# Edge counts and the first layer's MLP put into one stage of a graph network kernel

## The chip, the cores and the metric

The kernel runs on one core of a Trainium2 chip. Its engines are TensorE (PE in the profile; its weight loads have a row of their own, PEld), VectorE (DVE), ScalarE (ACT), GpSimd (POOL) and SyncE (SP, which only issues DMAs here). The metric is the device time of one execution in microseconds. Before the change it was 4397.59 us, the median of three runs (4393.01 to 4402.19).

## The reference, cut to what matters

Four graph layers follow each other on 1250 nodes of 512 features and 40000 edges; each adds its result to `x` and normalises the sum. The first layer is the one that the change touches:

```python
agg = segment_sum(edge_attr_96, dst, num_segments=1250)
h = relu(concat([x, agg]) @ W1 + b1)        # (512 + 96) -> 1024
h = relu(h @ W2 + b2)                       # 1024 -> 1024
y = h @ W3 + b3                             # 1024 -> 512
x = layernorm(x + layernorm(y) * gamma + beta)
```

The third layer needs, for every node, the mean of its neighbours' features. The kernel gets that as a product with a matrix of counts (how many edges go from node i to node j), which it builds from the edges early on and keeps in DRAM as `counts_d`.

## The kernel before, in words

Nodes are padded to 1280: ten tiles of 128 rows (`TILES`), or, where nodes stand in the free direction, three column pieces of 512, 512 and 256 (`CHUNKS`). Everything in the first layer is float32. One matmul of the MLP shows as two matmul records, the bfloat16 ones of the counts as one.

The program is a row of stages, each a `Block` in which all engines start together and at whose end they meet at a barrier. In order:

- `sort_edges` sorts the edges into 88 groups of 512 (`GROUPS`), by tile of the source node, and scatters their records to DRAM. It also sums the edge features for the first layer (`sums_t`).
- `count_edges` goes over the 88 groups. SP fetches the group's records two groups ahead (L464). POOL turns the source node of each of the four subtiles into a one-hot matrix `key_hot` of 128x128 (L499), with two buffers, so it may start group n when group n-2 has been counted. DVE makes three and ACT one of the four wide one-hot matrices `other_wide` of 128x1280 (L556; L514 and L520), each with one buffer, so that each waits for the same subtile of the group before. TensorE multiplies the two (12 bfloat16 matmuls a group, L539) into three banks of PSUM, in turn banks 0 to 2 and 4 to 6, and DVE adds the result to `counts` in SBUF (L566). The groups are worked off by `over_groups`: the first eight and the last four written out, the others in a hardware loop, on every engine. At the end SP writes `counts` (6.4 MB) to DRAM, and the block lasts until that has landed (`sp.wait_ge(counts_out, 16)`).
- `mlp_layer` then turns `x` (L650, 40 transposes), computes the hidden layers features first (L667, twice) and the output rows first (L813). All eight banks of PSUM are used in turn, and ACT and DVE empty them alternately. Between these four steps there is a barrier. POOL adds `beta` to `x` in the block of the output rows (L904), and DVE measures each row there (L709). `apply_norm` and `add_scaled` follow.

The MLP's weights (8.9 MB with `gamma` and `beta`) are loaded whole, on SP's queue, between the record fetches of groups 4 to 8 (L469).

What sets the order: the order of the code on each engine, and semaphores. No planner is at work. The bank use of the counts is

```python
ps = [k.psum[:, 4 * b:4 * b + 4, :] for b in range(2)]
```

of which the fourth bank of each (3 and 7) is never written, as 1280 columns fill two and a half banks.

Of the kernel before, what the change touches and what calls it, by code (L numbers as in the profile page):

```python
# [21 lines left out]
P = 128  # L22
# [3 lines left out]
COLS = TILES * P  # L26
# [24 lines left out]
FF = 256  # L51

# [372 lines left out]
def count_edges(k, loaded, loads):  # L425

    nc = k.nc  # L430
    with ExitStack() as ctx:
        def sb(name, shape, dt=F32):
            return ctx.enter_context(nc.sbuf_tensor(name, shape, dt))

        counts = sb("counts", [P, TILES * COLS])
        record = [sb(f"record{b}", [P, SUB, REC]) for b in range(SLOTS)]
        other_f = [sb(f"other_col{b}", [P, SUB]) for b in range(2)]
        key_hot = [sb(f"key_hot{b}", [P, SUB, P], BF16) for b in range(2)]
        other_hot = [sb(f"other_wide{t}", [P, COLS], BF16) for t in range(SUB)]
        minus_other = [sb(f"minus_other{b}", [P, 1]) for b in range(2)]  # L440
        distance = sb("distance", [P, COLS], F16)

        cleared = k.sem("cleared")
        rec_in = [k.sem(f"rec_in{b}") for b in range(SLOTS)]
        key_ready, other_float, other_ready = k.sem("key_ready"), k.sem("other_float"), k.sem("other_ready")
        negated, distanced, act_ready = k.sem("other_negated"), k.sem("other_distance"), k.sem("act_other_ready")
        tile_counted, group_added, counts_out = k.sem("tile_counted"), k.sem("group_added"), k.sem("counts_out")

        ps = [k.psum[:, 4 * b:4 * b + 4, :] for b in range(2)]
        with nc.Block() as block:  # L450
            @block.sync
            def _(sp):
                for b in range(SLOTS):
                    sp.wait_ge(k.scattered[b], EF // CHUNK // SLOTS * 16 * CHUNK)

                def fetch(near):
                    n = near(2)
                    if not n.exists():
                        return
                    if n.reaches(SLOTS):  # L460

                        sp.wait_ge(key_ready, n.g - SLOTS + 1)
                        sp.sem_inc(k.sp_ready, 1)
                    sp.dma_start(record[n.slot][:], k.records[bass.ds(n.g * GROUP, GROUP), :]  # L464
                                 .rearrange("(p t) c -> p t c", p=P)).then_inc(rec_in[n.slot], 16)
                    if n.fixed and SLOTS <= n.g < 2 * SLOTS + 2:

                        for out, in_ in loads[(n.g - SLOTS) * 2:(n.g - SLOTS) * 2 + 2]:
                            sp.dma_start(out, in_).then_inc(loaded, 16)  # L469

                over_groups(sp, fetch, 2, 0)
                sp.wait_ge(group_added, GROUPS)
                sp.dma_start(k.counts_d[:, :], counts[:]).then_inc(counts_out, 16)

                sp.wait_ge(counts_out, 16)

            @block.gpsimd
            def _(pool):
                nc.gpsimd.memset(counts[:], 0.0).then_inc(cleared, 1)

                def key_hots(near):
                    n = near(1)
                    if not n.exists():
                        return
                    pool.wait_ge(rec_in[n.slot], 16 * n.round + 16)
                    if n.reaches(2):

                        pool.wait_ge(tile_counted, (n.g - 1) * SUB)
                        pool.wait_ge(other_ready, (n.g - 1) * (SUB - 1))
                        pool.wait_ge(distanced, n.g - 1)  # L490
                    pool.sem_inc(k.pool_ready, 1)
                    nc.gpsimd.tensor_copy(other_f[n.two][:], record[n.slot][:, :, C_OTHER].bitcast(I32)
                                          ).then_inc(other_float, 1)
                    pool.wait_ge(other_float, n.g + 1)
                    pool.sem_inc(k.pool_ready, 1)
                    nc.gpsimd.tensor_scalar(minus_other[n.two][:], other_f[n.two][:, SUB - 1:SUB], -1.0, None, ALU.mult
                                            ).then_inc(negated, 1)
                    for t in range(SUB):
                        last = nc.gpsimd.tensor_scalar(key_hot[n.two][:, t], k.lane[:], record[n.slot][:, t, C_KEY:C_KEY + 1],  # L499
                                                       None, ALU.is_equal)  # L500
                    last.then_inc(key_ready, 1)

                over_groups(pool, key_hots, 1, 0)

            @block.scalar
            def _(act):
                def other(near):

                    n = near(0)
                    act.wait_ge(negated, n.g + 1)  # L510
                    if n.reaches(1):

                        act.wait_ge(act_ready, n.g)
# [1668 lines left out]
```

## Time and profile before

| | |
|---|---|
| median of 3 runs | 4397.59 us |
| the profiled execution's own time | 4401.06 us |
| its span | 4398.9 us |
| mean granted TensorE clock | 0.945 of full |
| first matmul of the counts | 644.8 us |
| last add of the counts ends | 972.1 us |
| first transpose of the MLP | 989.1 us |
| last matmul of the MLP | about 1304 us |
| first instruction of the first norm (L748) | 1306.2 us |

Times are microseconds from the start of the span. The metric's time of the profiled execution is 2.2 us above its span, and 3.5 us above the median of the runs. A granted clock of 1.00 is TensorE at 2.4 GHz, 0.50 is 1.2 GHz.

### The profile page before, as it was taken

What the parts mean: (1) busy time and instruction counts of PE and PEld (TensorE: products, weight loads), DVE (VectorE), ACT (ScalarE), POOL (GpSimd) and SP (SyncE); (2) the same over time, 40 slices, a digit from 0 to 9 for tenths busy, and PEclk for the clock granted to TensorE, in tenths of its full rate; (3) what the DMA queues carried; (4) which work ended last, traced back from release to release, by engine and by line L of the source; (5) the groups of instructions that cost most, each with busy time, mean ns of one, the idle gap of its engine ahead of it and who ended that gap; (6) DMA issues with size and microseconds to landing.
All of it is one profiled execution on the core that took longest, in us unless ns stands there. A gap on an engine that the chain in (4) does not pass through costs nothing. (4 is left out here: it accounts for less than half of the span.)

```text
span 4398.9 us, 65605 instructions
## 1 busy us (share of the span) xinstructions
PE 3744.3 (85%) x19500; PEld 2473.2 (56%) x19523; DVE 2399.2 (55%) x4277; ACT 1787.7 (41%) x3519; POOL 1967.7 (45%) x1967
## 2 busy tenths in 40 slices
PE   7999926659983899996999999994979998799984
PEld 4666612225532577774777777772445776357762
DVE  6444417861024599995888888874331344224345
ACT  1111017751001355554666666651112664126641
POOL 1888889970000466666999999950000000000001
PEclk9999969999996799998999999997999999899997
DMA  3222222010001466786555555533100100000000
GB/s 89 52 51 51 44 56 67 22 75 0 0 0 31 138 199 197 198 179 172 157 160 158 159 159 158 158 91 131 61 0 28 38 24 1 20 18 19 24 1 24
DMA packets 296551, 352.91 MB, mean 80 GB/s; under 512 B 127045, under 2 KB 234689, under 8 KB 296170
## 3 DMA queue, kind: packets, MB, share of 16 engines
q0 software_dynamic: 60928, 168.30, 14.7%
q1 hardware_dynamic: 217846, 164.89, 13.1%
q10 hardware_dynamic: 17652, 18.05, 1.2%
q8 instruction: 78, 1.28, 0.1%
q14 instruction: 47, 0.39, 0.0%
HBM read 299.49 MB, written 51.28 MB: 80 GB/s over the span
## 5 line engine op out<-in xcount | busy, mean ns | idle before, releaser
L300 PE MATMUL psum<-other_hot,attr_parts 125*96 125x512 bf16 (+1 forms) x2880 | 524.6, 345 | 44.6 <-DVE other_hot L364 44.6
L280 POOL DMA_INDIRECT records<-stage,index x320 | 441.5, 1380 | 179.8 <-issue 179.8
L1504 PEld LDWEIGHTS psum<-message,scaled 128*128 128x128 f32 x2112 | 402.4, 191 | 205.1 <-issue 169.0
L1504 PE MATMUL psum<-message,scaled 128*128 128x256 f32 x2112 | 514.1, 380 | 0.0
L1467 POOL TENSOR_SCALAR mhot<-lane,rec_m 128x128 bf16<-128x128 f16 x352 | 466.9, 1327 | 12.4
L300 PEld LDWEIGHTS psum<-other_hot,attr_parts 125*96 125x96 bf16 x2880 | 341.9, 124 | 226.4 <-DVE attr_parts L358 32.0
L1536 ACT ACTIVATE scaled<-mhot,rec_m 128x128 f32<-128x128 bf16 x1408 | 445.1, 390 | 2.1 <-POOL mhot L1467 2.1
L1457 POOL DMA_INDIRECT xsrc<-xs_d,rec_m x352 | 363.1, 1032 | 107.1 <-issue 63.1
L1168 POOL DMA_INDIRECT source<-p_d,rec_h x352 | 333.6, 948 | 168.1 <-issue 82.7
L539 PE MATMUL psum<-other_wide,key_hot 128*128 128x512 bf16 (+1 forms) x1034 | 207.4, 348 | 193.0 <-POOL key_hot L499 191.7
L1502 PE MATMUL psum<-message,scaled 128*128 128x512 f32 x704 | 360.2, 593 | 0.0
L1525 ACT ACTIVATE left<-psum 128x512 f32<-128x512 f32 x352 | 210.1, 597 | 325.3 <-PE psum L1489 325.3
L1973 DVE CUSTOM_DVE_ANT_0 s<-psum,near_by 128x1280 f32<-128x1280 f32 x160 | 232.2, 1489 | 187.9 <-PE psum L1885 177.6
L1569 DVE TENSOR_TENSOR message<-weights,xsrc 128x768 f32<-128x768 f32 x352 | 334.1, 949 | 0.0
L1862 POOL COPY q<-qt 128x512 f32 (+1 forms) x20 | 12.1, 609 | 671.9 <-POOLq L611 669.2
L1489 PE MATMUL psum<-mix,stack 128*128 128x512 f32 x704 | 286.8, 489 | 30.2 <-DMA stack<-stack_d 19.5
L1563 DVE TENSOR_TENSOR weights<-left,psum 128x512 f32<-128x512 f32 x352 | 241.5, 686 | 125.0 <-ACT left L1525 96.9
L1947 ACT ACTIVATE pt<-psum 128x512 f32<-128x512 f32 x400 | 221.5, 595 | 203.5 <-PE psum L1900 203.5
L1853 POOL COPY sums<-summed 128x8 f32 (+1 forms) x20 | 3.8, 190 | 626.9 <-ACT s L1936 626.9
L499 POOL TENSOR_SCALAR key_hot<-lane,record 128x128 bf16<-128x128 f16 x352 | 273.6, 791 | 0.0
L539 PEld LDWEIGHTS psum<-other_wide,key_hot 128*128 128x128 bf16 x1056 | 97.2, 99 | 303.2 <-issue 113.7
L1900 PE MATMUL psum<-ident,s 128*128 128x128 f32 x1600 | 231.9, 284 | 39.8 <-ACT pt L1947 37.7
(282 smaller groups left out, 6466.4 us busy)
## 6 DMA issues: line engine op xcount, KB each, us to landing
stack<-stack_d SPq DMA_DIRECT2D x352, 128.0 KB, 3.6
stack_d<-parts SPq DMA_DIRECT2D x176, 128.0 KB
features<-in_edge_attr SPq DMA_DIRECT2D x20, 750.0 KB
near_by<-by_target_d SPq DMA_DIRECT2D x20, 640.0 KB, 4.0
w<-in_L_gnn_W SPq DMA_DIRECT2D x4, 2048.0 KB
record<-records SPq DMA_DIRECT2D x88, 80.0 KB, 1.8
rec_h<-records SPq DMA_DIRECT2D x88, 80.0 KB
rec_m<-records SPq DMA_DIRECT2D x88, 80.0 KB, 2.7
```

The source lines that it names most:

```text
L280: nc.gpsimd.indirect_dma_start(k.records[:, :], bass.IndirectOffsetOnAxis(ap=index[b][:, f:f + 1], axis=0), stage[b][:, f, :], None).then_ ...
L300: mm = nc.tensor.matmul(ps_sums[:, c0:c0 + cw], parts[n.two][:, j, f], hot[f][:, c0:c0 + cw], start=n.fixed and n.g == 0 and f == 0 and j ...
L499: last = nc.gpsimd.tensor_scalar(key_hot[n.two][:, t], k.lane[:], record[n.slot][:, t, C_KEY:C_KEY + 1], None, ALU.is_equal)
L539: last = nc.tensor.matmul(ps[n.two][:, c, 0:cw], key_hot[n.two][:, t], other_hot[t][:, c0:c0 + cw], start=t == 0, stop=t == SUB - 1)
L1168: nc.gpsimd.indirect_dma_start(source[n.slot][:, t, :], None, k.p1_d[:, :], bass.IndirectOffsetOnAxis(ap=record[n.slot][:, t, C_OTHER:C_OT ...
L1457: nc.gpsimd.indirect_dma_start(source[n.slot][:, t, :], None, k.xs_d[:, :], bass.IndirectOffsetOnAxis(ap=record[n.slot][:, t, C_OTHER:C_OT ...
L1467: nc.gpsimd.tensor_scalar(hot[n.two][:, t], k.lane[:], record[n.slot][:, t, C_KEY:C_KEY + 1], None, ALU.is_equal).then_inc(hot_ready, 1)
L1489: last = nc.tensor.matmul(ps[t % 2].rearrange("p q u -> p (q u)"), stack[n.slot][:, t // 2, kind, (t % 2) * P:(t % 2 + 1) * P].bitcast(F32 ...
L1502: nc.tensor.matmul(by_kind, scaled[t][:, 0], message[t][:, 0:4], start=t == 0, stop=False)
L1504: last = nc.tensor.matmul(by_kind[:, 0:2 + m:1 + m], scaled[t][:, 1 + m], message[t][:, 4 + m:8:3 - m], start=False, stop=t == SUB - 1 and ...
L1536: last = nc.scalar.activation(scaled[t][:, m], hot[n.two][:, t], ACT.Copy, scale=record[n.slot][:, t, SH + m:SH + m + 1])
L1569: v.tensor_tensor(mt[:, 1:7].rearrange("p (q m) u -> p q m u", q=2), wt[:, 2:4].unsqueeze(2).broadcast_to([P, 2, 3, P]), x1.unsqueeze(1).b ...
```

## The change

`count_edges`, `mlp_weights` and `mlp_layer` are replaced by one function, `count_and_mlp`. The MLP is cut into pieces, listed in the order of one node chunk after the other: transposes of its tiles, hidden layer one, hidden layer two, output rows. Each of these but the transposes has two halves. The list is shared out over the 88 groups by the number of columns that TensorE streams. TensorE does `count(g)` and then the pieces of `share[g]`.

```diff
+def mlp_pieces():
+    pieces, bank = [], 0
+    for c, (c0, cw) in enumerate(CHUNKS):
+        tiles = range(c0 // P, (c0 + cw) // P)
+        for t in tiles:
+            pieces.append((4 * P // 4, "flip", bank, c, t, 1))
+            bank += 1
+        for kind, over, columns in (("first", range(HIDDEN // P), (2 * cw, 3 * cw)), ("second", range(HIDDEN // P), (4 * cw, 4 * cw)),
+                                    ("rows", tiles, (4 * D, 4 * D))):
+            for at in over:
+                for half in range(2):
+                    pieces.append((columns[half], kind, bank, c, at, half))
+                bank += 1
+    return pieces
+def shared_out(pieces, groups):
+    whole, done, share = sum(p[0] for p in pieces), 0, [[] for _ in range(groups)]
+    for piece in pieces:
+        share[min(groups - 1, done * groups // whole)].append(piece)
+        done += piece[0]
+    return share
...
+            w1 = [sb(f"w1_{b}", [P, 4, P]) for b in range(RING)]
+            w2 = [sb(f"w2_{b}", [P, 8, P]) for b in range(RING)]
...
+            ps_mlp = [k.psum[:, 3], k.psum[:, 7]]
...
+                def _(sp):
+                    fetch_weights("first", 0, 0)
+                    fetch_weights("first", 0, 1)
+                    for out, in_ in ((w1e[:], a["L0_gnn_W1"][D:D + EA96, :]), (b1[:], columns(a["L0_gnn_b1"])),
+                                     (b2[:], columns(a["L0_gnn_b2"])), (w3[:], weight(a["L0_gnn_W3"])),
+                                     (b3[:], row_of(a["L0_gnn_b3"]))):
+                        sp.dma_start(out, in_).then_inc(mlp_loaded, 16)
+                    for b in range(SLOTS):
+                        sp.wait_ge(k.scattered[b], EF // CHUNK // SLOTS * 16 * CHUNK)
+                    for g in range(-2, GROUPS):
...
+                        for _, kind, _, c, at, half in share[g + 2] if g + 2 < GROUPS else ():
+                            if half == 0 and (kind, c, at) not in (("first", 0, 0), ("first", 0, 1)):
+                                fetch_weights(kind, c, at)
+                    sp.wait_ge(group_added, GROUPS)
+                    sp.dma_start(k.counts_d[:, :], counts[:]).then_inc(counts_out, 16)
...
+                def _(act):
+                    other(turn(0))
+                    act.wait_ge(mlp_loaded, 16 * 5)
+                    for g in range(GROUPS):
+                        if g + 1 < GROUPS:
+                            other(turn(g + 1))
+                        for _, kind, bank, c, at, half in share[g]:
+                            if half == 1:
+                                drain(kind, bank, c, at)
...
+                def _(pe):
+                    pe.wait_ge(k.x_loaded, 32)
+                    pe.wait_ge(mlp_loaded, 16 * 5)
+                    for g in range(GROUPS):
+                        count(turn(g))
+                        for _, kind, bank, c, at, half in share[g]:
+                            if bank >= 2 and (half == 0 or kind == "flip"):
+                                pe.wait_ge(mlp_drained, bank - 1)
...
+            with nc.Block() as block:
+                def _(act):
+                    act.dma_start(be[:], spread(a["L0_gnn_beta"])).then_inc(affine_in, 16)
+                    act.dma_start(g[:], spread(a["L0_gnn_gamma"])).then_inc(affine_in, 16)
+                def _(pool):
+                    pool.wait_ge(affine_in, 32)
+                    nc.gpsimd.tensor_tensor(k.x[:], k.x[:], be[:][:, None, :].broadcast_to([P, TILES, D]), ALU.add
+                                            ).then_inc(shifted, 1)
+                def _(dve):
+                    for t in range(TILES):
+                        nc.vector.bn_stats(stats[:, t, 0], y[:, t]).then_inc(k.norm, 1)
+            k.norm_n += TILES
+            apply_norm(k, y, stats, D)
+            add_scaled(k, y, g)
+            with nc.Block() as block:
+                def _(sp):
+                    sp.wait_ge(counts_out, 16)
```

TensorE, ACT and SP now have all 88 groups written out; POOL and DVE keep their hardware loop. The weights of both hidden layers are fetched in blocks of 128 output columns into rings of four, once for each node chunk, so three times in all. ACT alone empties the two banks of the MLP. A first piece of a layer waits until ACT has emptied the last bank of the layer before (`first`, `second` and `rows` on TensorE). `gamma` and `beta` are loaded in a block of their own after the counts, where POOL adds `beta` to `x` and DVE takes the row statistics.

The order on TensorE before, at the end of the counts: group 87, a barrier, all transposes, a barrier, the first hidden layer (`other_wide` and `key_hot` are the one-hots of the counts, `x_rows` the nodes, `xt` their transpose).

```order
L539 MATMUL psum<-other_wide,key_hot 128x512 [waits act_other_ready]
L539 MATMUL psum<-other_wide,key_hot 128x512
L539 MATMUL psum<-other_wide,key_hot 128x256
L450 UNCONDITIONAL_BRANCH
L612 UNCONDITIONAL_BRANCH [waits barrier_Pool_Activation_PE_DVE_SP_release]
L650 MATMUL psum<-ident,x_rows 128x128 [waits x_loaded]
L650 MATMUL psum<-ident,x_rows 128x128 x31
```

The order on TensorE now, at the start of the counts: the last subtile of group 0, then its share, then group 1.

```order
L627 MATMUL psum<-other_wide,key_hot 128x512 [waits act_other_ready]
L627 MATMUL psum<-other_wide,key_hot 128x512
L627 MATMUL psum<-other_wide,key_hot 128x256
L633 MATMUL psum<-ident,x_rows 128x128 x8
L633 MATMUL psum<-ident,x_rows 128x128 [waits mlp_drained]
L633 MATMUL psum<-ident,x_rows 128x128 x3
L633 MATMUL psum<-ident,x_rows 128x128 [waits mlp_drained]
L633 MATMUL psum<-ident,x_rows 128x128 x3
L643 MATMUL psum<-xt,w_0 128x512 [waits w1_in0,mlp_drained]
L643 MATMUL psum<-xt,w_0 128x512 x3
L647 MATMUL psum<-sums_t,w1e 128x512
L627 MATMUL psum<-other_wide,key_hot 128x512 [waits other_ready,key_ready]
```

The first MLP pieces have moved between the counts, and there is no barrier between them. The waits for `mlp_drained` are waits for ACT.

ACT's order now, over the same groups: after each pair of one-hot steps come the banks that the share has filled.

```order
L581 ACTIVATE distance<-node,minus_other 128x1280 [waits act_other_ready,other_negated,mlp_loaded]
L587 ACTIVATE other_wide<-distance,ones_row 128x1280 [waits tile_counted,other_distance]
L596 ACTIVATE xt<-psum 128x4x128 [waits mlp_filled] x4
L598 ACTIVATE h<-psum,b 128x512 [waits mlp_filled]
L581 ACTIVATE distance<-node,minus_other 128x1280 [waits act_other_ready,other_negated]
L587 ACTIVATE other_wide<-distance,ones_row 128x1280 [waits tile_counted,other_distance]
```

The drains stand behind a step (`L587`) that waits for all four subtiles of the group just before them on TensorE.

SP's order now, at the start of the stage: seven loads stand ahead of the first record fetch, where there was none.

```order
L514 DMA w_0<-in_L_gnn_W 128x4x128
L514 DMA w_1<-in_L_gnn_W 128x4x128
L526 DMA w1e<-in_L_gnn_W 96x1024
L526 DMA b<-in_L_gnn_b 128x8x1 x2
L526 DMA w<-in_L_gnn_W 128x8x512
L526 DMA b<-in_L_gnn_b 1x512
L537 DMA record<-records 128x160 [waits scattered2,scattered3,scattered1,scattered0]
```

All of them start after the barrier that ends the sort.

## Rows read from the trace of the kernel before

**Rows 1.** Busy time of each engine by stage, counts to first norm.

```profile
core 0: us, PE busy (x) PEld busy (x) DVE busy (x) ACT busy (x) POOL busy (x), PEclk, DMA share, GB/s
644.40:972.10 327.70, 207.37 (x1034) 97.14 (x1056) 264.63 (x349) 236.97 (x174) 301.50 (x522) 0.99 0.16 50
972.10:989.07 16.97, 0.00 (x0) 0.03 (x1) 0.00 (x1) 0.00 (x0) 0.00 (x0) 0.54 0.90 386
989.07:997.11 8.04, 6.99 (x40) 6.78 (x41) 3.46 (x5) 2.98 (x5) 0.00 (x0) 0.69 0.01 2
997.11:1304.70 307.59, 305.18 (x804) 150.94 (x804) 27.59 (x43) 14.78 (x24) 10.98 (x1) 1.00 0.00 0
```

**Rows 2.** Timeline of a counted group: start, length, what [idle before, releaser].

```profile
960.29 2.34 PE L539 MATMUL psum<-other_wide,key_hot 128*128 128x512 bf16 x12 [1.27 <-POOL key_hot L499]
960.78 3.07 POOL L499 TENSOR_SCALAR key_hot<-lane,record 128x128 bf16<-128x128 f16 x4
960.84 1.36 ACT L514 ACTIVATE distance<-node,minus_other 128x1280 f16<-128x1280 f16 x1 [0.35 <-POOL minus_other L496]
961.21 1.61 DVE L556 TENSOR_SCALAR other_wide<-node,other_col 128x1280 bf16<-128x1280 f16 x3
962.73 1.36 ACT L520 ACTIVATE other_wide<-distance,ones_row 128x1280 bf16<-128x1280 f16 x1 [0.53 <-PE psum L539]
963.39 1.49 DVE L566 TENSOR_TENSOR counts<-counts,psum 128x1280 f32 x1 [0.57 <-issue]
963.91 2.34 PE L539 MATMUL psum<-other_wide,key_hot 128*128 128x512 bf16 x12 [1.28 <-POOL key_hot L499]
```

**Rows 3.** Timeline: dense TensorE work in sort and in the MLP.

```profile
488.59 25.80 PEld L300 LDWEIGHTS psum<-other_hot,attr_parts 125*96 125x96 bf16 x144 [1.55 <-DVE attr_parts L358]
997.11 3.67 PE L667 MATMUL psum<-xt,w 128*128 128x512 f32 x8 [1.05 <-PEq L611]
1084.21 6.25 PE L667 MATMUL psum<-h,w 128*128 128x512 f32 x14 [0.84 <-PEq L611]
1222.78 7.11 PE L813 MATMUL psum<-w,h 128*128 128x512 f32 x16 [0.84 <-PEq L611]
```

**Rows 4.** Timeline: ACT empties transposed tiles, and the MLP's banks.

```profile
994.79 0.60 ACT L582 ACTIVATE xt<-psum 128x512 f32<-128x512 f32 x1 [0.58 <-PE psum L650]
995.66 0.60 ACT L582 ACTIVATE xt<-psum 128x512 f32<-128x512 f32 x1 [0.28 <-PE psum L650]
1001.75 0.69 ACT L589 ACTIVATE h<-psum,b 128x512 f32<-128x512 f32 x1 [5.49 <-PE psum L667]
```

**Rows 5.** Timeline of a later stage, float32 and bfloat16 matmuls in turn.

```profile
1701.12 1.13 PE L1215 MATMUL psum<-attr_t,hid_f 32*128 32x256 f32 x4
1702.18 0.83 PE L1219 MATMUL psum<-hot_t,ph_parts 128*128 128x256 bf16 x6
```

**Rows 6.** Timeline: how the counts begin.

```profile
629.68 10.76 POOL L479 MEMSET counts<- 128x12800 f32 x1 [3.23 <-POOLq L211]
640.39 0.18 POOL L492 CAST other_col<-record 128x4 f32<-128x4 int32 x1
644.76 6.53 PE L539 MATMUL psum<-other_wide,key_hot 128*128 128x512 bf16 x23 [75.28 <-POOL key_hot L499]
```

**Rows 7.** Window in which the MLP's weights are loaded (columns as rows 1).

```profile
645.00:660.00 15.00, 10.99 (x48) 4.91 (x47) 11.33 (x16) 10.63 (x8) 13.17 (x23) 0.86 0.96 321
```

**Rows 8.** DMA issues: size, us from issue to landing.

```profile
record<-records SPq DMA_DIRECT2D x88, 80.0 KB, 1.8
counts_d<-counts SPq DMA_DIRECT2D x1, 6400.0 KB, 16.5
```

**Rows 9.** Timeline: shift of x, end of the MLP, start of its norm.

```profile
1222.77 10.98 POOL L904 TENSOR_TENSOR x_rows<-x_rows,be 128x5120 f32<-128x5120 f32 x1 [255.31 <-ACTq L688]
1304.62 1.28 DVE L709 BATCH_NORM_STATS2 stats<-h 128x6 f32<-128x512 f32 x2
1306.21 0.83 DVE L748 BATCH_NORM_AGGREGATE mv<-stats 128x2 f32<-128x6 f32 x10 [0.32 <-PEq L688]
```

More of the change, by code:

```diff
@@ L422, in _ @@
                 over_chunks(dve, fill)
[L425 to L513, printed above, removed]
-                    nc.scalar.activation(distance[:], k.node[:], ACT.Abs, bias=minus_other[n.two][:, 0:1]
-                                         ).then_inc(distanced, 1)
-                    act.wait_ge(distanced, n.g + 1)
-                    if n.reaches(1):
-                        act.wait_ge(tile_counted, n.g * SUB)
-                    nc.scalar.activation(other_hot[SUB - 1][:], distance[:], ACT.Relu, bias=k.ones[:, 0:1], scale=-1.0
-                                         ).then_inc(act_ready, 1)
-                over_groups(act, other, 0, 0)
-            @block.tensor
-            def _(pe):
-                def count(near):
-                    n = near(0)
-                    pe.wait_ge(key_ready, n.g + 1)
-                    if n.reaches(2):
-                        pe.wait_ge(group_added, n.g - 1)
-                    for t in range(SUB):
-                        if t < SUB - 1:
-                            pe.wait_ge(other_ready, n.g * (SUB - 1) + t + 1)
-                        else:
-                            pe.wait_ge(act_ready, n.g + 1)
-                        for c, (c0, cw) in enumerate(CHUNKS):
-                            last = nc.tensor.matmul(ps[n.two][:, c, 0:cw], key_hot[n.two][:, t], other_hot[t][:, c0:c0 + cw],
-                                                    start=t == 0, stop=t == SUB - 1)
-                        last.then_inc(tile_counted, 1)
-                over_groups(pe, count, 0, 0)
-            @block.vector
-            def _(dve):
-                v = nc.vector
-                dve.wait_ge(cleared, 1)
-                def other(n, t):
-                    if t == 0:
-                        dve.wait_ge(other_float, n.g + 1)
-                    if n.reaches(1):
-                        dve.wait_ge(tile_counted, (n.g - 1) * SUB + t + 1)
-                    v.tensor_scalar(other_hot[t][:], k.node[:], other_f[n.two][:, t:t + 1], None,
-                                    ALU.is_equal).then_inc(other_ready, 1)
-                def add(n):
-                    dve.wait_ge(tile_counted, n.g * SUB + SUB)
-                    if n.reaches(1):
-                        dve.wait_ge(group_added, n.g)
-                    row_tile = dve.value_load(k.group_tile[0:1, bass.ds(n.g, 1)], min_val=0, max_val=TILES - 1)
-                    here = counts[:, bass.ds(row_tile * COLS, COLS)]
-                    v.tensor_tensor(here, here, ps[n.two].rearrange("p c n -> p (c n)")[:, 0:COLS],
-                                    ALU.add).then_inc(group_added, 1)
-                def step(near):
-                    for t in range(SUB - 1):
-                        if near(0).exists():
-                            other(near(0), t)
-                        if t == SUB - 2 and near(-1).exists():
-                            add(near(-1))
-                over_groups(dve, step, 0, 1)
@@ L1103, in edge_hidden @@
         half = sb("half", [P, 1])
[L1105 removed]
+        rec_in, earlier = k.rec_in, 16 * (GROUPS // SLOTS)
         source_in = [k.sem(f"h_source_in{b}") for b in range(SLOTS)]
@@ L2116, in program @@
         k.x_loaded = k.sem("x_loaded")
+        k.rec_in = [k.sem(f"rec_in{b}") for b in range(SLOTS)]
         k.pool_ready, k.dve_ready, k.sp_ready = k.sem("pool_ready"), k.sem("dve_ready"), k.sem("sp_ready")
```

255 lines of the change are left out of this document (205 added, 50 removed).

## The prediction

> **What bounds the kernel now.** I read first the busy time of the engines by stage [rows 1]. From the first count (644.4 us) to the end of the MLP (1304.7) the core passes four stretches, and the reader should see in each what TensorE does. In the counts it works 207 of 328 us, at a granted clock of 0.99, while POOL is busy 302 of 328. Then for 17 us nothing computes: `counts` is being written to DRAM. The transposes take 8 us at a low clock, and in the MLP proper TensorE works 305 of 308 us at full clock while all others are nearly idle. So one stretch is bound by POOL and the next by TensorE, and they need each other's idle engine.
>
> Then the timeline of one group [rows 2]. Matmuls of two groups begin at 960.29 and 963.91, a period of 3.62 us. TensorE has waited 1.27 us before each for `key_hot`, and POOL's four builds take 3.07 us, to which its conversions and their waits add the rest of 3.62. ACT needs 2.72 us a group, DVE 1.61 + 1.49 = 3.10 us. The period is POOL's.
>
> **The change part by part.** All terms are for the stretch from the first count at 644.4 (the window of [rows 1]; the first matmul's record begins at 644.76 [rows 6]) to the first instruction of the norm at 1306.2 [rows 9]: 661.8 us before. After the change TensorE has the counts and the MLP in one queue.
>
> *Counts on TensorE.* The record of 12 matmuls in [rows 2] is 2.34 us long, with an end that the next would overlap. Dense bfloat16 work with the same mix of 512 and 256 columns shows 144 loads in 25.80 us [rows 3], 2.15 us for 12. 88 groups: 189 us. Bounds: 189 to 88 × 2.34 = 206. I take 189, since in the new order matmuls follow directly.
>
> *MLP on TensorE.* First layer 997.11 to 1084.21 less the 0.84 us wait: 86.3. Second 1084.21 to 1222.78 less 0.84: 137.7. Output rows 1222.78 to about 1304: 81.2 (the profile table) [rows 3]. Transposes: ACT drains every second tile at 0.87 us distance [rows 4], so 0.44 a tile, ten 4.4. Sum 309.6. Every matmul stays, with its width; only the order changes.
>
> *Does anything else become the bound of a group?* A mean group is now 2.15 + 309.6/88 = 5.67 us of TensorE. POOL needs 3.62, ACT 2.72 plus 68 drains of 0.6 to 0.7 over 88 groups, 0.5: 3.2; DVE 3.10 [rows 2, 4]. All are below 5.67, and all are a buffer ahead: `key_hot` of group n is begun when group n-2 is counted, `other_wide` of each subtile is rebuilt during the MLP pieces. Behind ACT's relu for the next group (released when a group is counted) stand the drains, and TensorE's next group waits for that relu only at its fourth subtile, 1.6 us in. Three groups (27, 55, 87) have an empty share; there the slack that was built up pays. I cost all that at nothing. Without that cover, a group with a piece of 3.4 us would cost POOL's 3.62 besides, the case of no overlap below.
>
> *Seams.* TensorE now changes between float32 and bfloat16 some 170 times (85 shares, in and out). The counts show no such change; a later stage does [rows 5]. There four float32 matmul records with 256 columns take from 1701.12 to 1702.18, 1.06 us, where half of the MLP's 0.43 us per record of 512 columns ([rows 3]: the 7.11 us record has 16) gives 4 × 0.215 = 0.86. That is 0.20 for a change which also changes the number of rows, the upper end: 34 us. The lower end is 0, as an interleaved load is hidden. I take 0.03 a seam, 5 us, near the lower end, because most of the 0.20 belongs to weights of 32 rows.
>
> *Stalls for ACT.* In group 0 and in group 35 four transposes go through two banks. ACT must first finish its relu (1.36 us), then drains four times 0.60 us, and the first layer waits for the last. From the end of the count that is about 1.4 + 4 × 0.65 + 0.3 = 4.3 us instead of 4 × 0.44 = 1.8, so 2.6 us twice, and about 1.5 for the two tiles of the third chunk. Two seams between layers fall inside a share (groups 75 and 83): the last drain, 0.69 plus hand-over, 1.1 us each. All others fall at a group's border, where 2.15 us of counting hide them. Sum 9 us; 3 to 15.
>
> *Start.* TensorE begins when POOL has built the first `key_hot`, 4.4 us after its 10.76 us memset [rows 6], under which the first records (1.8 us to land [rows 8]) were hidden. Now seven loads stand ahead of them on SP: 0.5 + 0.4 + 2.1 MB. In the window in which the weights were loaded the queue moved 321 GB/s [rows 7], so 9 us, and SP issues the seven in about 5 us. The first record lands at about 629.8 + 2 + 9 + 2 = 643 instead of before 640.4, and the first count begins 3 to 4 us later. I take 4 (1 to 12, if the 2048 elements of 4 bytes in the two biases are slow). The first matmuls are again at half clock: the 6.53 us record of 23 matmuls [rows 6] is 2.4 us longer than two dense groups. Here that hits one group and a few transposes: of the same size, 3 us (2 to 5), and it is in the sum because the 189 and 309.6 are at full clock.
>
> *End.* The barrier and the 16.5 us write [rows 8] leave the path: the write starts when the last group is added, and what hides it is the norm of the MLP and the residual, 30 us of DVE and ACT. What is late instead is the block with `gamma` and `beta`. It used to be loaded in group 8, and POOL's shift of `x`, 10.98 us [rows 9], was hidden under the output rows. Now TensorE's last count is followed by the add (1.5 us and hand-over, 1.7), a barrier (0.5), two DMA issues and their landing, then the 10.98 us, then a barrier (1). The row statistics (0.69 each, ten: 7 us) lie beside the shift. The landing is not in the trace: alone it would be like the record's 1.8 us plus 1 us of issue; behind the whole counts write it would be some 16 us. I take 5, since both queues share the DMA engines. Sum 19 us (16 to 31), plus one more barrier for the wait on the write, 1 us: 20.
>
> The write is one DMA of 16.5 us at 386 GB/s [rows 1, 8], with a DMA share of 0.90, so the engines have little room beside it; loads that had to stand behind it would land about 12 us later, 4288 in all. The Trainium skill ("DMA: Bandwidth & Descriptors", "Queues, rings and completion order") says that each DMA engine goes round between the queues that have work, packet by packet; by that the small loads on ACT's queue do not stand behind the write, which speaks for the short landing. No row here shows two such queues at once.
>
> *Sum.* 189 + 309.6 + 5 + 9 + 3 = 515.6 on TensorE, + 4 at the start + 20 at the end = 540. Against 661.8: 122 us less. The later stages keep their code. Profiled span 4398.9 - 122 = 4277, its execution's time 4401.06 - 122 = 4279, and as that execution stands 3.5 us above the median, the median 4276.
>
> **The rivals.**
>
> *Seams cost what [rows 5] shows, and operands come late.* If each of 170 seams costs 0.20 us and counts stay at 2.34, that is 29 + 17 = 46 us more: 4322. For it: TensorE's queue has to switch weights and wait on up to four semaphores at each. Against: in [rows 5] the bfloat16 group that follows float32 starts without a gap, and the 144 dense matmuls of the sort wait on a semaphore every nine.
>
> *No overlap.* If a group still needs its 3.62 us besides the piece (one of the single-buffered one-hots only made after the piece), the stage is 88 × 3.62 + 309.6 = 628, and with 4 + 9 + 20 = 661: 4397, no change. Against: DVE and ACT are released by the counts, not by the pieces.
>
> *Slower: the granted clock falls in the mixed stage.* The MLP had 1.00 while it worked without a pause; the counts had 0.99 with pauses of 1.27 us in every 3.62 [rows 1, 2]. If the alternation between banks and data types let the clock fall to 1.2 GHz, TensorE's 499 us would double. The gain of 122 is used up once 122/499, a quarter of that work, runs at the low level; at a third, 166 us, the time is 4276 + 166 = 4442. For it: after waits for data the clock does fall (0.86 while counts begin [rows 7], 0.69 in the transposes). Against: the new stage has fewer and shorter pauses than the counts. The Trainium skill ("TensorE: Matmul & The Clock Gate", "A second HAM failure mode: psum-queue depth-cycling") says that matmul groups that cycle through PSUM banks with small pauses can make the clock swing between its levels; the counts here do just that, with 0.99, so the trace disagrees. By the rule the time would be this rival's.
>
> *More gain.* With seams, ACT's stalls, the start, the cold clock and the end at their lower ends it would be 5 + 6 + 3 + 1 + 3 = 18 us less: 4258.
>
> **How the numbers follow.** Forecast and its neighbourhood (4264 to 4300, with the late landing at 4288): 0.68. Costly seams, 4300 to 4335: 0.16. More gain, below 4264: 0.08. No overlap, 4380 to 4400: 0.04, half of it within the band of no change. The clock, slower: 0.04. What a measurement of this kernel can tell from no change is about 0.2%, 9 us. So faster 0.94, same 0.02, slower 0.04. The range 4254 to 4320 leaves out the clock and no overlap, half of costly seams and a little of more gain, 0.18. All lower ends together give the 4258 above, all upper ends (counts +17, seams +29, stalls +6, start +8, cold +2, end +12) 4350; I put the lower end of the range 4 us below the first, for what a measurement can be off.
>
> **What would show it.** Right: between the first count and the last, TensorE busy above 95% at clock 1.00, with a count every 5.7 us on average; POOL's `key_hot` ending well before TensorE's group begins; the write of `counts` beside the norm; an 11 us POOL instruction alone on the path before the norm, beginning 5 to 8 us after the last add. Wrong: TensorE waiting before a group for `key_hot`, `other_wide` or a weight block; more than 0.1 us between a count and its piece; a granted clock below 0.95 in the stage; a first count after 652 us; the shift of `x` beginning some 16 us after the add.

## The result and the profile after

The changed kernel takes 4283.0 us, the median of four runs (4280.85 to 4283.75), against 4399.89 us for the kernel before in the same comparison: a ratio of 0.9735, 95% interval 0.9719 to 0.9752. That is 117 us less, where 122 were forecast, and inside the range of 4254 to 4320. The profiled execution took 4282.65 us, with a span of 4280.9.

The stage itself, in a window over the changed kernel from its first count (647.31) to the end of its last (columns as in [rows 1]):

```profile
647.31:1157.12 509.81, 503.17 (x1900) 252.87 (x1900) 270.92 (x348) 271.34 (x242) 243.22 (x521) 1.00 0.18 50
```

TensorE is busy 503 of 510 us, at full clock on average (0.54 in the first group alone, 647.31 to 651.22). Before, the same work took a stretch of 328 us, 25 us of write and transposes, and a stretch of 308 us [rows 1].

The timeline of a group in the changed kernel shows how little is lost between the two kinds of work (start, length, what, idle before and releaser):

```profile
737.18 2.33 PE L627 MATMUL psum<-other_wide,key_hot 128*128 128x512 bf16 x12
739.35 3.60 PE L657 MATMUL psum<-h,w 128*128 128x512 f32 x8
742.78 2.33 PE L627 MATMUL psum<-other_wide,key_hot 128*128 128x512 bf16 x12
```

A count takes 2.17 us from its start to that of the piece, the piece 3.43 us to the next count. That is 0.43 us for each of its eight records, as in the MLP before. Neither seam costs anything here, and over the whole stage next to nothing: 88 counts of 2.17 us, the MLP's 309.6, the waits below (6.6) and the slow first group (1.7) add up to 508.9 of the 509.8 us, which leaves about 0.9 us for some 170 changes. What TensorE waited for in the whole stage is this list of waits (us in total, times, longest; the first is the pause before the first count):

```profile
PE psum L627 <- POOL key_hot L567: 79.1, 1, 79.1
PE psum L643 <- ACT xt L596: 3.1, 3, 1.7
PE psum L633 <- ACT xt L596: 2.2, 2, 1.1
PE psum L667 <- ACT h L600: 0.7, 1, 0.7
PE psum L657 <- ACT h L598: 0.6, 1, 0.6
```

So 6.6 us of waits for ACT, all at the transposes and the two seams between layers that fall inside a share. POOL, the bound before, now waits itself, for DVE to be through with the group before:

```profile
POOL other_col L560 <- DVE other_wide L701: 207.0, 74, 7.6
```

The end of the stage is another matter. Timeline of the changed kernel:

```profile
1154.79 2.33 PE L627 MATMUL psum<-other_wide,key_hot 128*128 128x512 bf16 x12
1157.88 1.49 DVE L711 TENSOR_TENSOR counts<-counts,psum 128x1280 f32 x1 [4.11 <-PE psum L627]
1159.39 0.33 SPq L543 DMA_DIRECT2D counts_d<-counts  x1
1160.13 0.39 ACTq L730 DMA_DIRECT2D be<-in_L_gnn_beta  x1
1160.56 1.26 ACTq L731 DMA_DIRECT2D g<-in_L_gnn_gamma  x1
1178.11 10.96 POOL L736 TENSOR_TENSOR x_rows<-x_rows,be 128x5120 f32<-128x5120 f32 x1 [30.33 <-DMA g<-in_L_gnn_gamma]
1189.60 0.77 DVE L922 BATCH_NORM_AGGREGATE mv<-mlp_stats 128x2 f32<-128x6 f32 x10 [23.40 <-PEq L727]
```

From the last count's end (1157.12) to the norm (1189.60) 32.5 us pass, in which the path is a load of half a megabyte (18 us) and then one POOL instruction (11 us). The DMA list of that stretch has the cause: the time from issue to landing is the last column.

```profile
counts_d<-counts SPq DMA_DIRECT2D x1, 6400.0 KB, 17.6
be<-in_L_gnn_beta ACTq DMA_DIRECT2D x1, 256.0 KB, 17.1
g<-in_L_gnn_gamma ACTq DMA_DIRECT2D x1, 256.0 KB, 17.5
```

All three land within 1.1 us of each other. The first load is issued 0.7 us after the write, the second 1.2, and both come in with its end. The packets of the two queues show how. Here one packet is one row of one partition: 51.2 KB in the write, 2 KB in a load; one small packet per engine ends each DMA. No row of the loads moves before 1166.0, 5.9 us after the first issue (why so late was not tested). From there to 1175.9, when the write's last row is through, the 16 engines together moved this (queue, packets, MB, share; q1 is SP's queue, q10 ACT's):

```profile
q1 hardware_dynamic: 80, 4.10, 99.7%
q10 hardware_dynamic: 80, 0.16, 4.2%
```

That is one row of a load for one row of the write. A row of the write takes an engine 16.5 / 8 = 2.06 us, and the two loads have 16 rows on each engine, of which 5 got through beside the write. The rest of their 288 packets followed when it was done:

```profile
q10 hardware_dynamic: 208, 0.36, 50.4%
```

To compare kernels I use, beside the times, one interval of each profile: from the start of POOL's memset of `counts` to the first instruction of the MLP's norm. It leaves out the sort, whose end moves by nearly 4 us from one profile to another, and the later stages, where profiles of unchanged code differ by up to 11 us (3086.6 to 3097.8 us from the first instruction of the norm to the end). It is read from one profile of each kernel. Before: 629.68 to 1306.21, 676.5 us. After: 628.37 to 1189.60, 561.2 us.

### The profile page after: what moved, and what is told of

It reads as the page before. It is cut to its first block and busy times, and to the rows that moved or that the text cites. A ratio compares the mean times of both kernels' runs of the same rounds, so it can differ in the third digit from the quotient of the medians.

```text
span 4280.9 us, 64999 instructions
## 1 busy us (share of the span) xinstructions
PE 3726.6 (87%) x19522; PEld 2469.6 (58%) x19523; DVE 2383.0 (56%) x4238; ACT 1804.6 (42%) x3558; POOL 1909.4 (45%) x1967
## 5 line engine op out<-in xcount | busy, mean ns | idle before, releaser
L701 DVE TENSOR_SCALAR other_wide<-node,other_col 128x1280 bf16<-128x1280 f16 x264 | 143.4, 558 | 265.3 <-PE psum L627 171.2
L2022 PEld LDWEIGHTS psum<-ident,s 128*128 128x128 f32 x1600 | 169.4, 141 | 110.8 <-ACT pt L2069 75.6
```

The source lines that it names most:

```text
L2022: last = nc.tensor.transpose(ps_t[(j + l) % 2][:, i * P:(i + 1) * P], s[j % 2][i % 2][:, c0:c0 + P], k.ident[:])
```

## The experiments

**The write after the loads.** The write moves from the end of the first block to the block of the loads.

```diff
-                    sp.dma_start(k.counts_d[:, :], counts[:]).then_inc(counts_out, 16)
...
+                @block.sync
+                def _(sp):
+                    sp.wait_ge(affine_in, 32)
+                    sp.dma_start(k.counts_d[:, :], counts[:]).then_inc(counts_out, 16)
```

> The write of the counts is issued only when gamma and beta have landed, in the block that shifts x; nothing else changes. Theory A (the two small loads waited 17 us behind the 6.4 MB write): they land some 3 us after their issue instead of 17.1, the shift of x begins 14 to 15 us earlier (now 1178.1 us), the write is still hidden by the norms, and the kernel takes 4268 to 4270 us. Theory B (a load that spreads one row over 128 partitions is slow by itself, whatever else runs): it lands 17 us after its issue again, 4283 us, or more if the write now ends late.

4267.0 us (4265.0 to 4272.15), ratio 0.9696 (0.9680 to 0.9713). The DMA list of this kernel:

```profile
counts_d<-counts SPq DMA_DIRECT2D x1, 6400.0 KB, 16.5
be<-in_L_gnn_beta ACTq DMA_DIRECT2D x1, 256.0 KB, 3.0
g<-in_L_gnn_gamma ACTq DMA_DIRECT2D x1, 256.0 KB, 3.4
```

The loads take 3 us alone. Theory A holds, and B, a load that is slow by itself, is out. Interval 548.3 us, 12.9 less than in the changed kernel: this is the whole amount by which the prediction of the end was short (below). The times are 16 us lower, somewhat more than was expected (4268 to 4270); the other 3 us lie outside the interval.

**The write in ten parts.**

```diff
-                    sp.dma_start(k.counts_d[:, :], counts[:]).then_inc(counts_out, 16)
+                    for b in range(TILES):
+                        sp.dma_start(k.counts_d[:, b * COLS:(b + 1) * COLS], counts[:, b * COLS:(b + 1) * COLS]).then_inc(counts_out, 16)
...
-                    sp.wait_ge(counts_out, 16)
+                    sp.wait_ge(counts_out, 16 * TILES)
```

> The write of the counts stays where it is, but is issued as ten DMAs of 1280 columns each (5 KB a row of a partition instead of 51 KB). Theory A1 (a DMA engine changes between queues only after a whole packet of rows, and the one big write is one packet on each engine): the small loads get in after one or two of the ten, each some 1.7 us, and land 4 to 7 us after issue; 4271 to 4274 us. Theory A2 (what was issued first is served first, or the engines are simply full for 16.5 us): they land at about 17 us again, 4283 us.

4280.1 us (4279.43 to 4281.0), ratio 0.9728 (0.9712 to 0.9744); interval 560.8 us. It told neither theory from the other, since SP was held up by its own issues. Timeline of this kernel:

```profile
1160.31 10.74 SPq L544 DMA_DIRECT2D counts_d<-counts  x10
1171.46 0.39 ACTq L731 DMA_DIRECT2D be<-in_L_gnn_beta  x1
1179.64 10.96 POOL L737 TENSOR_TENSOR x_rows<-x_rows,be 128x5120 f32<-128x5120 f32 x1 [30.95 <-DMA g<-in_L_gnn_gamma]
```

Ten issues took 10.74 us, where one takes 0.33, and the barrier waited for SP. A write cut into many DMAs held up the engine that issued it, and all that stood behind its barrier. What SP waited for in those 10.74 us was not tested.

**The write in four parts.** The same edit with four quarters.

> As the changed kernel, with the write of the counts issued as four DMAs of a quarter (12.8 KB a row), which SP should be able to issue in 1.5 us, so that the small loads are issued as early as in the changed kernel (the ten were not: SP was busy with them for 10.7 us and the barrier waited for it, so that run told nothing). Theory A1 (a DMA engine serves a queue's whole packet, here a quarter of the write, and then the other queue): the loads land after one or two quarters, 6 to 10 us after issue instead of 17, and the kernel takes 4272 to 4277 us. Theory A2 (the loads stay behind everything that was issued before them): 17 us, 4283 us.

4279.7 us (4277.83 to 4280.93), ratio 0.9723 (0.9707 to 0.9739); interval 559.1 us. Neither time came. The DMA list of this kernel:

```profile
counts_d<-counts SPq DMA_DIRECT2D x4, 1600.0 KB, 11.1
be<-in_L_gnn_beta ACTq DMA_DIRECT2D x1, 256.0 KB, 9.3
g<-in_L_gnn_gamma ACTq DMA_DIRECT2D x1, 256.0 KB, 13.3
```

The first load lands after 9.3 us, before the write is through, and the second 4 us later; with the write in one piece both landed at 17. A2, strict order of issue, does not fit the first. A1 gave the first load's time (6 to 10 us) and missed the second, and POOL waits for both. Its turn, a whole DMA of the write, is not what the packets show. From the first row of the loads to the end of the write (1166.8 to 1176.4) they again go about one for one:

```profile
q1 hardware_dynamic: 310, 3.56, 87.7%
q10 hardware_dynamic: 288, 0.52, 14.2%
```

So the two queues take turns row by row in both kernels, and what changed is the length of a turn: a quarter of the write has rows of 12.8 KB, 0.5 us each, and the nine packets of a load on each engine then take the 4.4 us that lie between the two landings. That the interval fell by only 2.1 us has a second reason: four issues took SP 3.06 us, and the barrier behind them let the loads be issued 2.7 us later.

**No overlap: all pieces after the last group.**

```diff
-            share = shared_out(mlp_pieces(), GROUPS)
+            share = [[] for _ in range(GROUPS - 1)] + [mlp_pieces()]
```

> All MLP pieces stand behind the last group, so that nothing of them lies between counts; same stage, rings, banks and code otherwise. Theory A (the gain is the overlap): the counts run at POOL's period again, 3.62 us a group, 325 us with the start, and the MLP takes its 310 us and some 9 us of stalls after them, 635 us instead of the 510 now from first count to last matmul; the landing behind the write is gone (about 14 us less), so 4283 + 125 - 14 = 4394 us, within 8. The four key_hot builds of a group take 3.07 us again, not 2.35. Theory B (the gain came from the barriers and the write that left the path): about 4283 us.

4396.2 us (4393.18 to 4402.7), ratio 0.9993 (0.9983 to 1.0002). The forecast of 4394 holds, and the kernel is as slow as before, though it has neither the barriers inside the MLP nor the write on its path. Interval 675.5 us, 114.3 more than in the changed kernel. The gain is the overlap. All else in the change nets 1 us against the kernel before (675.5 against 676.5 us): what left the path, the 17 us of the write and the barriers, is about made up for by the later start (2.8 us), the slower MLP (321 us against 316 with its transposes) and a block of 16 us before the norm. In its timeline the old period of 3.60 to 3.62 us is back, with TensorE waiting for POOL:

```profile
961.84 2.34 PE L627 MATMUL psum<-other_wide,key_hot 128*128 128x512 bf16 x12 [1.28 <-POOL key_hot L567]
962.33 3.06 POOL L567 TENSOR_SCALAR key_hot<-lane,record 128x128 bf16<-128x128 f16 x4
965.44 2.34 PE L627 MATMUL psum<-other_wide,key_hot 128*128 128x512 bf16 x12 [1.26 <-POOL key_hot L567]
```

**More work for POOL.** Two further one-hots a group, to a buffer `spare` of its own.

```diff
+                        for t in range(2):
+                            nc.gpsimd.tensor_scalar(spare[n.two][:, t], k.lane[:], record[n.slot][:, t, C_KEY:C_KEY + 1],
+                                                    None, ALU.is_equal)
```

> As the changed kernel, with two one-hots more a group on POOL, written to a buffer that nobody reads: 1.2 to 1.5 us more of POOL's time a group, 4.2 to 4.4 us instead of 3.0. Theory A (TensorE alone sets the period, 5.7 us on average, and the others have room): no difference, 4283 us within 4, though groups with a short share may cost 2 or 3 us in all. Theory B (POOL's chain still counts in part): up to 88 x 1.2 = 106 us more.

4286.5 us (4285.3 to 4289.09), ratio 0.9741 (0.9724 to 0.9757). Interval 562.0 us, 0.8 more than in the changed kernel, all of it before the first count, which began 19.8 us after the start of the memset instead of 18.9. Of the 3.4 us in the times, the rest lies outside the interval. The extra work, 107 us in all, is hidden; the row from the grouped list of this kernel:

```profile
L568 POOL TENSOR_SCALAR spare_hot<-lane,record 128x128 bf16<-128x128 f16 x176 | 107.2, 619 | 0.0
```

Theory A: the stage is TensorE's alone, with room on POOL.

**Records first.** The fetches of the first two groups go ahead of the seven loads.

```diff
+                    for n in (turn(0), turn(1)):
+                        sp.dma_start(record[n.slot][:], k.records[bass.ds(n.g * GROUP, GROUP), :]
+                                     .rearrange("(p t) c -> p t c", p=P)).then_inc(rec_in[n.slot], 16)
                     fetch_weights("first", 0, 0)
...
-                        if n.exists():
+                        if n.exists() and n.g >= 2:
```

> The first two record fetches stand ahead of the seven loads on SP's queue. Theory A (the start is late because the records queue behind 3 MB): POOL starts right after its memset, the first count 3 to 4 us earlier against the memset (18.9 us after its start now, 15.1 before the change), 4279 us. Theory B (the first count also waits for the loads themselves, W3 above all): it gains nothing or 1 us, 4282 to 4283 us.

4281.6 us (4281.03 to 4285.15), ratio 0.9731 (0.9715 to 0.9747): the times do not tell it from the changed kernel. The interval does: 556.7 us, 4.5 less. The timeline of this kernel, with POOL's memset from 628.92, has the first count 15.0 us after it began, as before the change; with the loads ahead it was 18.9:

```profile
643.87 3.73 PE L630 MATMUL psum<-other_wide,key_hot 128*128 128x512 bf16 x12 [75.10 <-DMA b<-in_L_gnn_b]
```

That is theory A's amount. The releaser is a warning: the wait that ended last is the one for the loads, as theory B had it, but only 0.3 us after `key_hot` was built. The two theories are that close together here. The 4279 us that were expected did not come in the times.

**Why four builds of POOL took 3.07 us before and 2.35 after.** This was not foreseen. The grouped rows give a mean of 791 ns for `key_hot` in the kernel before (first line) and of 617 in the changed one (second):

```profile
L499 POOL TENSOR_SCALAR key_hot<-lane,record 128x128 bf16<-128x128 f16 x352 | 273.6, 791 | 0.0
L567 POOL TENSOR_SCALAR key_hot<-lane,record 128x128 bf16<-128x128 f16 x352 | 212.0, 617 | 0.0
```

To find out why, I took the serial kernel, with DVE's one-hots reduced to one column (the counts and all that depends on them are then not the reference's):

```diff
+                        w = COLS if n.fixed and n.g == 0 else 1
-                        v.tensor_scalar(other_hot[t][:], k.node[:], other_f[n.two][:, t:t + 1], None,
+                        v.tensor_scalar(other_hot[t][:, 0:w], k.node[:, 0:w], other_f[n.two][:, t:t + 1], None,
```

> The serial kernel (all MLP pieces after the last group), with DVE's three one-hots a group only one column wide after group 0, so that the counts and all that follows from them are not the reference's. Theory A (POOL's four builds took 3.07 us in the counts of before because DVE's one-hots, running at the same time, keep it off the memory port that they share; in the changed kernel they fall beside DVE's pauses and take 2.35): the builds take 2.35 us here, POOL's period falls from 3.61 to 2.9 to 3.0 us and the kernel to 4396 - 88 x 0.65 = 4339 us, unless ACT (2.72 us of work a group and two hand-overs) becomes the bound at about 3.3 us: 4368 us. Theory B (the builds are slower because POOL runs without pause, or for TensorE's traffic): 3.07 us as before, 4396 us.

4334.7 us (4331.03 to 4341.25), 61 us less than the serial kernel, and an interval of 612.6 us, 63 less. Its timeline:

```profile
800.07 2.34 PE L627 MATMUL psum<-other_wide,key_hot 128*128 128x512 bf16 x12 [0.55 <-POOL key_hot L567]
800.57 2.35 POOL L567 TENSOR_SCALAR key_hot<-lane,record 128x128 bf16<-128x128 f16 x4
802.97 2.34 PE L627 MATMUL psum<-other_wide,key_hot 128*128 128x512 bf16 x12 [0.56 <-POOL key_hot L567]
```

The builds take 2.35 us and the period is 2.90 us, though POOL still runs without pause and TensorE's work is the same, so theory A. The bound of the kernel before was POOL plus 0.72 us a group of DVE in its way; 88 times that are the 63 us.

**The shift early.** `gamma` and `beta` are loaded at group 8, records come first, POOL shifts `x` in one instruction after its last group, and DVE measures eight rows in groups 85 and 86.

```diff
                     over_groups(pool, key_hots, 1, 0)
+                    pool.wait_ge(affine_in, 32)
+                    pool.wait_ge(mlp_filled, last_bank["flip", len(CHUNKS) - 1] + 1)
+                    nc.gpsimd.tensor_tensor(k.x[:], k.x[:], be[:][:, None, :].broadcast_to([P, TILES, D]), ALU.add
+                                            ).then_inc(shifted, 1)
...
+                        if n.fixed and n.g in (85, 86):
+                            for t in range(4 * (n.g - 85), 4 * (n.g - 84)):
+                                measure(t)
```

> gamma and beta are loaded during group 8, POOL shifts x after its last key_hot, once all tiles are transposed, DVE measures eight of the ten rows during groups 85 and 86, and the first two record fetches stand ahead of the weights. The block of its own is gone. From the last count's end to the norm: add 2.2 us, two measurements 1.3, barrier 0.4, so 4 us instead of 32.5; with the earlier start, 4283 - 28.5 - 4 = 4251 us, within 4. If the shift of x on POOL (11 us) does not fit behind the last groups, up to 5 us more: 4256.

4257.2 us (4253.58 to 4265.9), ratio 0.9679 (0.9663 to 0.9695); interval 534.4 us, 26.8 less than in the changed kernel where 32.5 were expected. The timeline shows why, and it is not the reason that I had allowed for:

```profile
1146.06 10.99 POOL L585 TENSOR_TENSOR x_rows<-x_rows,be 128x5120 f32<-128x5120 f32 x1
1148.19 10.13 DVE L717 TENSOR_SCALAR other_wide<-node,other_col 128x1280 bf16<-128x1280 f16 x3 [0.70 <-PE psum L643]
1157.54 3.89 PE L643 MATMUL psum<-other_wide,key_hot 128*128 128x512 bf16 x12 [4.41 <-DVE other_wide L717]
```

Three instructions of DVE that take 1.56 us end 10.13 us after their start, 1.3 us after POOL's long one has ended. TensorE waits 4.41 us for them, and the last group then runs at a granted clock of 0.58: 3.89 us for what took 2.33. The Trainium skill ("SBUF — State Buffer", "Who interferes with whom") says that DVE and POOL share a pair of ports under an exclusive lock: where a DVE instruction uses both of its ports, whichever of the two engines issues first keeps the pair for its whole instruction. The rows above agree: DVE's three, 1.56 us of work, end 1.3 us after POOL's 10.99 us are over. So does the direction of the 3.07 us builds, where POOL was the one held up.

**The transposes ahead.** As before, and the tiles of the next chunk are transposed one by one between the pieces of the second hidden layer.

```diff
+                if kind == "second" and ahead and at % 2 == 0:
+                    flips(c + 1, [ahead.pop(0)])
```

> As the one before, and the transposes of the second and third chunk stand singly between the pieces of the second hidden layer of the chunk before, instead of all at once ahead of the chunk. If the waits of TensorE for ACT at groups 35 and 70 cost what I gave them (2.6 and 1.5 us), 4 us less than that run, 4247 us; if ACT has caught up there anyway, no difference.

4254.3 us (4252.13 to 4257.49), ratio 0.9664 (0.9648 to 0.9680); interval 530.3 us, 4.1 less, as expected. The 4247 us that were expected did not come, as they were counted from a run before that was itself slower than expected. The times of these two kernels overlap; the interval and the waits for ACT at the transposes (5.3 us before, 1.2 left, below) carry the verdict.

```profile
PE psum L667 <- ACT xt L620: 0.7, 1, 0.7
PE psum L657 <- ACT xt L620: 0.5, 1, 0.5
```

**The shift in tiles.** Ten POOL instructions of one tile, three after each of the builds for groups 85, 86 and 87, and one last.

```diff
+                        if n.fixed and GROUPS - 3 <= n.g < GROUPS:
+                            shift(range(3 * (n.g - GROUPS + 3), 3 * (n.g - GROUPS + 4)))
```

> As the run with the transposes ahead, but the shift of x is ten instructions of one tile (about 1.1 us each) between and after the last builds of key_hot, not one of 11 us. In the two runs before, three one-hots of DVE that take 1.56 us took 10.13 us while the long shift ran, and TensorE waited 4.4 us for them before the last group, which then ran at half clock. If the long POOL instruction shuts DVE out for its whole length, short ones cost DVE at most 1 us at a time, which it has: 4.4 + 1.4 = 6 us less from the memset of the counts to the norm (530.3 us in the run with the transposes ahead), 524 to 525 us, and 4248 us in all. If DVE was slowed by something else (its measurements, PSUM), the wait stays and nothing is gained.

4247.4 us (4245.46 to 4250.82, five runs), ratio 0.9656 (0.9643 to 0.9669); interval 523.8 us. Timeline:

```profile
1142.59 5.44 POOL L592 TENSOR_TENSOR x_rows<-x_rows,be 128x512 f32<-128x512 f32 x4
1143.90 4.47 DVE L735 TENSOR_SCALAR other_wide<-node,other_col 128x1280 bf16<-128x1280 f16 x3
1148.05 2.33 PE L661 MATMUL psum<-other_wide,key_hot 128*128 128x512 bf16 x12
```

DVE's one-hots still take 4.47 us beside POOL's short instructions, but TensorE's last group begins without a wait and takes 2.33 us, its time at full clock. The wait of the two kernels before was the long instruction's doing. This is the best kernel: 36 us faster than the changed one, 154 faster than before.

## Why the prediction was right, and where not

- *The mechanism* held: two stages bound by different engines became one that TensorE fills. TensorE 509.8 us from first to last count, forecast 515.6. The serial kernel shows that this is the gain: without it the rest of the change is worth 1 us.
- *Counts and MLP at their dense rates* (189 and 309.6): the rows show 2.17 us a count and 3.43 a half of the second layer. Right.
- *Seams* (5 us taken, 0 to 34 as bounds): zero in the rows, about 0.9 us in the whole stage. The change of type alone does not make the 0.20 us of [rows 5]; what made it (weights of 32 rows, perhaps) was not tested. The 0.43 us per record that it was worked out with does not follow from the record named (7.11 us for 16 is 0.44), but is the distance between starts.
- *Waits for ACT* (9 us): 6.6 us, at the places that were named. Right within its bounds.
- *Start* (4 us later, 3 us cold): the first count began 18.9 us after the start of the memset, against 15.1 before. The first group took 3.91 us at a granted clock of 0.54 instead of 2.17, so the cold clock cost 1.7 us there where 3 were taken, and the transposes after it hid behind ACT.
- *Others hidden under TensorE*: right, and with more room than counted, as POOL's builds became shorter. A further 1.2 us of POOL a group cost the stage nothing.
- *The end* was the step that failed: 20 us forecast, 32.5 measured. The term that was mis-sized is the landing of `gamma` and `beta`, put at 5 us, "since both queues share the DMA engines", and measured at 18 (1160.13 to 1178.11). Alone they take 3. The prediction had the late landing as a neighbour (4288), and leant on the wrong side of it. It also leant on the Trainium skill ("DMA: Bandwidth & Descriptors", "Queues, rings and completion order"), by which a DMA engine goes round between the queues that have work, a packet of each at a time, typically 9 to 17 descriptors. The trace agrees that the engines go round, but the turn here was a single row: 80 rows for 80 rows. What the prediction left out is the price of a turn. Behind this write each turn costs 2.06 us, one of its eight rows per engine, and a load needs eight of them. That taking turns means a short landing was the error; the rows of the kernel before (16.5 us, 128 partitions on 16 engines) would have given the price.
- *The signs that it named* for the end went the same way. The shift of `x` began 18.7 us after the add (1159.37 to 1178.11), the sign named for a late landing ("some 16 us"). And the write did not run beside the norm: it had landed at 1177, 12.6 us before the norm began.
- *The sum*: TensorE's stretch came out 6 us shorter than forecast (509.8 against 515.6, seams and waits for the most part), the end about 13 us longer, the start as forecast. The difference, 7 us, is that between 4276 and 4283; the sort's end and the later stages move by several us of their own, so that it is no finer than that. That the forecast is no further off is in part luck, as half of the miss at the end was made up by terms on TensorE that were taken too high.
- *The rivals*: costly seams, no overlap and a falling clock did not come. The clock was 1.00 on average over the stage, with two kinds of matmul and all eight banks in use; what the prediction cites from the Trainium skill ("TensorE: Matmul & The Clock Gate", "A second HAM failure mode: psum-queue depth-cycling") did not show here.

## What to carry to other kernels

Where two stages are bound by different engines, put the second engine's work between the steps of the first, in banks and buffers of their own, and give each step a like share: here that gave 98% of TensorE's dense rate ((191 + 309.6) us of work in 509.8) without a cost per change. Then look at what the fused stage ends with: a small load issued just behind a transfer of large rows pays one large row for each of its own, and here landed with that transfer. So load what the next step needs long before, or start the large transfer after it. A long POOL instruction is not free under DVE's work even where both have idle time: here it held up DVE's wide 16-bit one-hots. Cut it into pieces that are shorter than DVE's slack.

## What the runs showed of the hardware that I had not expected

- A load of 256 KB on ACT's queue took 3.0 us alone, 17.1 us behind one write of 6.4 MB on SP's queue, and 9.3 and 13.3 us (the two loads) behind the same write in four parts.
- While both queues had work, the DMA engines moved about one row of the loads for one row of the write, whatever the rows' size: 80 packets for 80 behind rows of 51.2 KB (2.06 us each on an engine), 288 for 310 behind rows of 12.8 KB (0.5 us each).
- One issue of that write took SP 0.33 us; four took 3.06 and ten 10.74, so that a barrier behind them came late.
- POOL's four builds of a 128x128 one-hot took 2.35 us beside idle or short DVE work and 3.07 us beside DVE's wide 16-bit one-hots. In the other direction, DVE's three went from 1.56 to 10.13 us beside one POOL instruction of 11 us.
- 0.0 us between bfloat16 and float32 matmuls, in either order, in the rows shown, and about 0.9 us in all over some 170 changes.
